# A fused four-layer kernel: work ahead of the first scores reordered, key splits moved, local attention tiles re-pipelined

### Which function is being tuned?

```python
x = x + xattn0(ctx, ctx, layernorm(x))          # 16 heads of 8, with relative positions
x = x + ffn0(layernorm(x))                      # fake-quantised, silu gate, inner width 352
x = x + xattn1(layernorm(x), ctx, ctx)          # 16 heads of 8
for l in range(2): x = local_layer(x)           # below

def cross attention 0:
    q, k, v = heads(queries @ Wq + bq), heads(keys @ Wk + bk), heads(values @ Wv + bv)
    energy = einsum('nqhd,nkhd->nhqk', q, k) + einsum('nqhd,qkhd->nhqk', q, rel)   # rel = rel_emb by distance
    energy = where(mask == 0, -1e20, energy)
    return (softmax(energy / sqrt(8)) @ v) * after_mask @ Wo + bo

def local_layer(x):                             # 8 heads of 64, window 64
    q, k, v = split(shift_token(x) @ wqkv, 3)
    q, k = l2norm(q) * q_scale, l2norm(k) * k_scale
    q, k = rotary_xpos(q, k)                    # q*cos*scale + rotate_half(q)*sin*scale, k likewise with /scale
    sim = where(mask, -max, 8 * q @ k^T)        # a block of 64 looks at itself and the block before it
    x = x + (softmax(sim) @ v) @ wo
    a, g = split(layernorm(shift_token(x)) @ w1 + b1, 2)
    return x + (a * gelu(g)) @ w2 + b2
```

### What does the change do?

In the first attention TensorE now projects keys 0, transposes the norm, projects queries 0, keys 1, queries 1, and makes the values last, into other banks (6 and 7 in place of 4 and 5); VectorE splits only keys 0 and queries 0 ahead of the loop. The copy of the values goes to chunk 2, the split of queries 1 from chunks 6-10 to 3-7, and the split of keys 1, in five steps, to chunks 8-12. The split of the second attention's keys 0 goes from ahead of the feed-forward norm to behind the quantisation of the hidden values, and their two copies on ScalarE behind the norm's root.

In the local layers the weighed values get banks 5 and 6, so the qkv product no longer waits for the division of the output. The row maximum is written negated in bfloat16, and two matmuls with the identity add it to the scores in PSUM; ScalarE takes the exponential from PSUM. The subtraction on VectorE goes away. VectorE rotates q and k straight from PSUM, without ScalarE's copy, and adds the two halves of the rotation itself in place of GpSimd. VectorE divides tile n-1 in iteration n, behind the maximum; the head norm of tile n+1 follows. TensorE transposes the probabilities before it projects the output of the tile before.

```diff
@@ -270,14 +270,14 @@
             project(w_x, A_WK, ctxT, 0, 0)
-            project(w_x, A_WK, ctxT, 1, 1)
-            values(0)
...
             pe.wait_ge(sem("yT"), 2)
-            for g in range(G):
-                pe.wait_ge(sem("proj"), g + 1)
-                project(w_x, A_WQ, YT, g, g)
+            project(w_x, A_WQ, YT, 0, 1)
+            project(w_x, A_WK, ctxT, 1, 2)
+            pe.wait_ge(sem("proj"), 2)
+            project(w_x, A_WQ, YT, 1, 1)
+            values(0)
@@ -285,6 +285,12 @@
                     pe.wait_ge(sem("expd"), c - 3)
+                if c == 0:
+                    pe.wait_ge(sem("st_set"), 2)
+                elif c == 2:
+                    pe.wait_ge(sem("proj"), 4)
+                elif c == NCH:
+                    pe.wait_ge(sem("st_set"), 3)
@@ -477,8 +485,7 @@
                         pe.wait_ge(sem("qkv_read"), b + n)
-                    if n >= 3:
-                        pe.wait_ge(sem("lo_norm"), b + n - 2)
+                        pe.wait_ge(sem("rotated"), b + n)
@@ -488,7 +495,7 @@
                     elif n >= 2:
-                        pe.wait_ge(sem("p_turned"), 2 * (b + n - 1))
+                        pe.wait_ge(sem("lo_norm"), b + n - 1)
@@ -499,7 +506,7 @@
                     if n >= 1:
-                        pe.wait_ge(sem("lless_max"), b + n)
+                        pe.wait_ge(sem("lexp"), b + n)
@@ -507,6 +514,13 @@
                     i.then_inc(sem("lscores"), 1)
+                def shift(n):
+                    pe.wait_ge(sem("lmax"), b + n + 1)
+                    for c in range(2):
+                        i = add(ps[:, 3 + c, :], ident_b[:, :],
+                                lneg[:, n % 2, 4 * c:4 * c + 4].rearrange("p (h o) -> p h o", o=1).to_broadcast([P, 4, P]))
+                    i.then_inc(sem("lshifted"), 1)
@@ -532,14 +546,12 @@
                 def weigh(n):
-                    pe.wait_ge(sem("qkv_read"), b + min(n + 3, NB))
-                    if n >= 1:
-                        pe.wait_ge(sem("lo_norm"), b + n)
+                    pe.wait_ge(sem("qkv_read"), b + n + 1)
...
                         s = 2 * (h % 4) + h // 4
-                        i = mm(ps[:, h // 4, 65 * (h % 4):65 * (h % 4 + 1)], P1[:, n % 2, P * h:P * (h + 1)],
+                        i = mm(ps[:, 5 + h // 4, 65 * (h % 4):65 * (h % 4 + 1)], P1[:, n % 2, P * h:P * (h + 1)],
@@ -548,15 +560,16 @@
                 for n in range(NB):
+                    shift(n)
...
                         turn_o(n - 1)
+                    turn_p(n)
...
                         project_o(n - 1)
-                    turn_p(n)
@@ -765,13 +785,12 @@
             split_stationary(w_x[:, A_REL:A_REL + 512], relA[:, :, :].rearrange("p g j -> p (g j)"),
-                             relB[:, :, :].rearrange("p g j -> p (g j)"), 512).then_inc(sem("st_set"), 1)
-            for g in range(G):
-                dve.wait_ge(sem("proj"), g + 1)
-                split_stationary(full[:, g, :], stA[:, g, :], stB[:, g, :], T).then_inc(sem("st_set"), 1)
-            dve.wait_ge(sem("st_set"), 3)
-            take_values(0)
-            dve.wait_ge(sem("proj"), 3)
+                             relB[:, :, :].rearrange("p g j -> p (g j)"), 512)
+            dve.wait_ge(sem("proj"), 1)
+            dve.wait_ge(sem("st_set"), 1)
+            split_stationary(full[:, 0, :], stA[:, 0, :], stB[:, 0, :], T)
+            dve.wait_ge(sem("proj"), 2)
+            dve.wait_ge(sem("st_set"), 2)
@@ -790,11 +809,16 @@
                     set_ring(c + RING - 1)
-                if 6 <= c < 11:
-                    if c == 6:
+                if c == 2:
+                    take_values(0)
+                if 3 <= c < 8:
+                    if c == 3:
...
                     settle()
-                    split_moving_step(full[:, 3, :], 1, c - 6)
+                    split_moving_step(full[:, 3, :], 1, c - 3)
+                if 8 <= c < 13:
+                    settle()
+                    split_stationary_step(full[:, 1, :], stA[:, 1, :], stB[:, 1, :], T, c - 8)
@@ -802,8 +826,6 @@
-            dve.wait_ge(sem("proj"), 5)
-            split_moving(full[:, 0, :])
@@ -841,6 +863,8 @@
                 quantise(HID0[0:r, t, :], ainv[0:r, 1:2], qtmp[0:r, t, :], hq[0:r, t, :], "hq" if t == 2 else None)
+            dve.wait_ge(sem("proj"), 5)
+            split_moving(full[:, 0, :])
@@ -902,30 +926,29 @@
                     dve.wait_ge(sem("squared"), b + n + 1)
-                    step(v.tensor_reduce(ss[:, :], SQ.rearrange("p (h j) -> p h j", j=LD), AX.X, ALU.add))
-                    settle()
-                    v.tensor_scalar(ss[:, :], ss[:, :], 1e-24, None, ALU.max).then_inc(sem("ss"), 1)
-                    u = heads(UQ[:, n % 2, :])
+                    u = ps[:, 0:2, :].rearrange("p s (h j) -> p s h j", h=LH)
                     tab = tabs[:, l, :, :, :].rearrange("p c s (o j) -> p c s o j", o=1)
-                    dve.wait_ge(sem("qkv_read"), b + n + 1)
...
                     step(v.tensor_tensor(heads(R[:, n % 2, :]), u, tab[:, 0].to_broadcast([P, 2, LH, LD]), ALU.mult))
-                    if b + n >= 1:
-                        dve.wait_ge(sem("rot_sum"), b + n)
...
                         .then_inc(sem("rotated"), 1)
+                    settle()
+                    dve.wait_ge(sem("rotated"), b + n + 1)
+                    step(v.tensor_tensor(R[:, n % 2, :], R[:, n % 2, :], T2, ALU.add))
+                    step(v.tensor_reduce(ss[:, :], SQ.rearrange("p (h j) -> p h j", j=LD), AX.X, ALU.add))
+                    settle()
+                    v.tensor_scalar(ss[:, :], ss[:, :], 1e-24, None, ALU.max).then_inc(sem("ss"), 1)
...
                     newton(ss[:, :], lr0[:, :], lnt, lr[:, :])
-                    dve.wait_ge(sem("rot_sum"), b + n + 1)
@@ -938,24 +961,10 @@
-                for n in range(NB):
-                    s = ps[:, 3:5, :].rearrange("p b (h k) -> p (b h) k", k=P)
-                    dve.wait_ge(sem("lscores"), b + n + 1)
-                    step(v.tensor_reduce(m1[:, n % 2, :], s, AX.X, ALU.max))
-                    settle()
-                    if n >= 2:
-                        dve.wait_ge(sem("pT_ps"), 2 * (b + n - 1))
-                    v.tensor_tensor(S1[:, n % 2, :].rearrange("p (h k) -> p h k", h=LH), s,
-                                    m1[:, n % 2, :].rearrange("p (h o) -> p h o", o=1).to_broadcast([P, LH, P]),
-                                    ALU.subtract).then_inc(sem("lless_max"), 1)
-                    if n + 2 < NB:
-                        rotate(n + 2)
-                    if n >= 1:
-                        add_output(n - 1)
+                def divide_output(n):
                     dve.wait_ge(sem("lo_ps"), b + n + 1)
-                    o = ps[:, 0:2, 0:260].rearrange("p b (h d) -> p b h d", h=4)
+                    o = ps[:, 5:7, 0:260].rearrange("p b (h d) -> p b h d", h=4)
@@ -963,8 +972,23 @@
                                     ALU.mult).then_inc(sem("lo_norm"), 1)
+                for n in range(NB):
+                    s = ps[:, 3:5, :].rearrange("p b (h k) -> p (b h) k", k=P)
+                    dve.wait_ge(sem("lscores"), b + n + 1)
+                    if n >= 2:
+                        dve.wait_ge(sem("lshifted"), b + n - 1)
+                    v.tensor_reduce(lneg[:, n % 2, :], s, AX.X, ALU.max, negate=True).then_inc(sem("lmax"), 1)
+                    if n >= 1:
+                        divide_output(n - 1)
+                    if 2 <= n + 1 < NB:
+                        unit_norm(n + 1)
                     if n + 2 < NB:
-                        unit_norm(n + 2)
+                        rotate(n + 2)
+                    if n >= 1:
+                        add_output(n - 1)
+                divide_output(NB - 1)
@@ -1052,13 +1076,13 @@
             take_output(0)
-            take_projection(4, w_x1, 0, 0, A_BQK + 2)
-            take_projection(5, w_x1, 1, 2, A_BQK + 3)
...
             norm_root(1)
+            take_projection(4, w_x1, 0, 0, A_BQK + 2)
+            take_projection(5, w_x1, 1, 2, A_BQK + 3)
@@ -1112,15 +1136,13 @@
-                def read_qkv(n):
+                def square(n):
                     act.wait_ge(sem("qkv_ps"), b + n + 1)
-                    qk = ps[:, 0:2, :].rearrange("p b c -> p (b c)")
...
                         act.wait_ge(sem("ss"), b + n)
-                    a(SQ, qk, ACT.Square).then_inc(sem("squared"), 1)
-                    if n >= 2:
-                        act.wait_ge(sem("rotated"), b + n - 1)
-                    step(a(UQ[:, n % 2, :], qk, ACT.Copy))
+                    a(SQ, ps[:, 0:2, :].rearrange("p b c -> p (b c)"), ACT.Square).then_inc(sem("squared"), 1)
+                def take_v(n):
@@ -1150,14 +1173,18 @@
                 for n in range(NB):
+                    act.wait_ge(sem("lshifted"), b + n + 1)
+                    if n >= 2:
+                        act.wait_ge(sem("pT_ps"), 2 * (b + n - 1))
```

(51 more changed lines are left out.)

### What did one profiled run look like?

One profiled execution on the slowest core, in us unless ns is written; L12 is line 12 of the kernel. 1 busy time (PEld: TensorE's weight loads), 2 busy tenths in 40 slices (PEclk: granted clock), 3 DMA queues, 4 the chain that ended last, 5 costly groups with the idle time before them and its releaser, 6 DMA issues.

```text
span 643.8 us, 10253 instructions
## 1 busy us (share of the span) xinstructions
PE 490.7 (76%) x4272; PEld 365.6 (57%) x4273; DVE 436.1 (68%) x826; ACT 224.2 (35%) x369; POOL 64.6 (10%) x34
## 2 busy tenths in 40 slices
PE   4389999999443778898767788766696787886757
PEld 2188999898212356677734555555253555655524
DVE  6989877952778889785257877662338667774243
ACT  2224333220431233335134433532344334542222
POOL 3300000000000400000011211110102111111020
PEclk9789999995755777789667988969596788986569
DMA  8100000010000000000000000000000000000000
GB/s 360 58 2 3 3 4 3 3 35 1 1 0 0 1 1 1 0 2 1 2 0 0 1 1 0 2 1 0 0 1 0 1 0 2 1 1 1 0 0 34
DMA packets 1485, 8.43 MB, mean 13 GB/s; under 512 B 160, under 2 KB 160, under 8 KB 1184
## 3 DMA queue, kind: packets, MB, share of 16 engines
q1 hardware_dynamic: 1440, 7.78, 3.1%
HBM read 7.26 MB, written 0.52 MB: 12 GB/s over the span
## 4 chain that ended last, share of the span: by engine, by line
PE 48%; DVE 34%; ACT 12%; issue 5%; DMA 1%; ACTq 0%; DVEq 0%
PE ps L231 11%; PE ps L483 7%; PE ps L328 5%; PE ps L577 4%; DVE blk L673 4%; PE ps L448 4%; PE ps L496 3%; PE ps L542 2%; DVE blk L915 2%; ACT PT L1158 2%; PE ps L435 2%; ACT blk L1123 2%; ACT blk L1120 2%; PE ps L584 2%; DVE stats L608 2%
## 5 line engine op out<-in xcount | busy, mean ns | idle before, releaser
L483 PE MATMUL ps<-w_f,full 128*128 128x512 f32 x96 | 61.4, 789 | 17.1 <-DVE blk L963 11.2
L1226 POOL TENSOR_TENSOR blk<-blk 128x1024 f32<-128x1024 f32 x16 | 37.5, 2343 | 213.5 <-DVE blk L921 213.5
L905 DVE TENSOR_REDUCE ss<-blk 128x16 f32<-128x1024 f32 x16 | 19.5, 1219 | 50.4 <-ACT blk L1120 50.4
L231 PE MATMUL ps<-blk,stA 128*128 128x64 bf16 (+1 forms) x576 | 49.7, 227 | 4.1 <-issue 4.1
L483 PEld LDWEIGHTS ps<-w_f,full 128*128 128x128 f32 x96 | 23.6, 264 | 45.4 <-issue 44.9
L1148 ACT ACTIVATE blk<-ps 128x512 f32<-128x512 f32 x16 | 9.6, 597 | 104.9 <-PE ps L496 104.9
L1046 ACT ACTIVATE St<-ps 128x512 f32<-128x512 f32 x32 | 19.1, 598 | 73.9 <-PE ps L231 73.9
L231 PEld LDWEIGHTS ps<-blk,stA 128*128 128x128 bf16 x576 | 34.8, 104 | 14.5 <-issue 8.4
L231 PE MATMUL ps<-blk,stB 128*128 128x64 bf16 (+1 forms) x288 | 39.7, 228 | 0.0
L328 PE MATMUL ps<-V,PT 128*64 128x9 f32 x512 | 37.8, 213 | 0.0
L542 PE MATMUL ps<-blk,PT 128*128 128x65 f32 x256 | 35.0, 295 | 3.5 <-ACT PT L1165 3.5
(11 more groups left out here) (196 smaller groups left out, 1089.6 us busy)
## 6 DMA issues: line engine op xcount, KB each, us to landing
w_f<-f_dram SPq DMA_DIRECT2D x2, 1689.0 KB, 13.6
w_x<-l_dram SPq DMA_DIRECT2D x1, 774.0 KB, 6.5
w_f<-ffn_dram SPq DMA_DIRECT2D x1, 561.0 KB, 8.2
w_f<-l_dram SPq DMA_DIRECT2D x1, 514.0 KB, 3.6
X<-x_dram SPq DMA_DIRECT2D x1, 512.0 KB, 3.6
ctxT<-ctxT_dram SPq DMA_DIRECT2D x1, 512.0 KB, 4.8
OT<-maskT_dram SPq DMA_DIRECT2D x1, 512.0 KB, 7.3
out_dram<-Z SPq DMA_DIRECT2D x1, 512.0 KB, 2.6
```

What stands on the lines that cost most here:

```text
L231: return mm(out, l, r, start=start, stop=False, skip_group_check=True)
L483: i = mm(ps[:, c, :], hT[:, n, :], W[:, F_QKV + 512 * c:F_QKV + 512 * (c + 1)], start=True, stop=True)
L905: step(v.tensor_reduce(ss[:, :], SQ.rearrange("p (h j) -> p h j", j=LD), AX.X, ALU.add))
L1226: g_.tensor_tensor(R[:, n % 2, :], R[:, n % 2, :], T2, ALU.add).then_inc(sem("rot_sum"), 1)
```

### How long did it take before?

| what | value |
|---|---|
| time, median of 3 (lowest to highest) | 645.08 us (642.61 to 645.52) |
| the profiled execution's own time / its span | 645.61 us / 643.8 us |
| busy, share of the span | TensorE 490.7 us (76%), VectorE 436.1 (68%), ScalarE 224.2 (35%), GpSimd 64.6 (10%) |
| chain that ended last, by engine | TensorE 48%, VectorE 34%, ScalarE 12%, issue 5%, DMA 1% |
| 27 to 60 us, chunks 0 to 9 of the first attention | TensorE 25.71 us busy, VectorE 30.09, ScalarE 10.57; granted clock 0.82 |
| 60 to 141 us, the later chunks | TensorE 79.72, VectorE 67.62, ScalarE 27.08; clock 0.98 |
| 323 to 450 us, attention of local layer 0 | TensorE 95.45, VectorE 84.49, ScalarE 52.46; clock 0.85 |
| 478 to 610 us, attention of local layer 1 | TensorE 100.97, VectorE 82.32, ScalarE 52.57; clock 0.80 |
| 379.8 to 393.6 us, one local tile | TensorE 11.17, VectorE 10.16, ScalarE 6.13, GpSimd 2.34; clock 0.88 |

### Did it help?

Run time went down by 5.9%.

The changed kernel takes 607.08 us (605.37 to 607.75), against 645.14 us before: a ratio of 0.9414, 95% interval 0.9383 to 0.9445. The profiled execution took 605.37 us, its span is 603.6 us.

A forecast was written before the change was run, and what follows sets the result against it. VectorE was taken to bound the first stage and set the pace of chunks 0 to 9, TensorE to be full from 60 us, and a ring to set local tiles; 645.1 - 1.7 - 4.2 - 15 = 624 us, 8 times in 10 612 to 635.

The forecast's parts named there:

- First attention, forecast 1.7 us: First attention: the loop starts about 5.6 us sooner, but only 1.7 us counts, moved to where TensorE is full.
- Feed-forward, forecast 4.2 us: Feed-forward: an earlier norm leaves 7 us, the moved key split gives back 2.8, net 4.2 us.
- 7 forecast: Feed-forward: norm begins at about 159.6 instead of 167.22; with weight transposes a little late, 7 us remain.
- 2.8 forecast: Feed-forward: the 4.4 us split sits where VectorE had waited 1.61 us for the down projection, giving back 2.8.
- Local tiles, forecast 15 us: Local layers: a tile falls from 13.80 to 12.7 us, 1.1 for each of 14 tiles, 15 us.
- this ring: Local tile: maximum 1.2, shift 0.6, qkv 4.3, square 1.0, rotation 2.6, addition 1.2, sum 1.4, output 0.3: 12.7 us.
- the alternative with a product of 3.2 us: Local tile: the same loop with qkv at 3.2 us, as elsewhere in the trace, takes 11.5 us; 12.7 was taken.
- Own banks remove that wait.: Local tile: own banks remove the qkv product's wait for the output division of the tile before, and VectorE's subtraction.
- The strongest other side, 649 us: Local tiles: in-order queue waits add 1.8 us, a tile takes 14.5, local layers lose 10, rest gives 6; slower 0.03.

### Why was the prediction wrong?

The forecast was 624 us, in a range of 612 to 635; the kernel takes 607.1. The direction was right, and so was the place, the tiles of the two local layers. The size was wrong, because the qkv product was counted at the length that it has at the low clock.

**First attention, forecast 1.7 us.** The second key split and the value copy leave the path ahead of the loop of scores, but come back in chunks that VectorE also limits, so most of the gain was expected to be lost again. This holds: the loop starts 5.5 us sooner (ring work at 26.02 in place of 31.50 us), but the stretch that TensorE fills begins only 2.4 us sooner (57.70 in place of 60.09).

**Feed-forward, forecast 4.2 us.** The norm no longer waits for the split of the second attention's keys and starts right behind the addition of the residual, 10.2 us sooner, of which 7.7 are this stage's (7 forecast). The split behind the quantisation gives back 2.1 (2.8 forecast), so 5.6 us are left. A kernel with all changes but those of the local layers took 635.0 us, 0.9866 of the time before (0.9800 to 0.9932), or 8.6 us less. That fits the sum of the two, though the second attention, whose code is the same, was 3.5 us shorter in its trace than before.

**Local tiles, forecast 15 us, measured 33: the step that failed.** A ring is a loop of steps, each released by the one before, that leads from one tile to the next and sets the time of a tile. The forecast named this ring: maximum, shift, qkv product, squares, rotation, addition, sum and output. It added it up with the product at its old 4.3 us, which gave 12.7 us a tile; the alternative with a product of 3.2 us, 11.5 a tile, was written down and set aside. The ring itself was right: in the trace VectorE's only wait in a tile is the one for the squares, and it then runs without a gap to the next maximum; TensorE's own queue, busy for 9.87 us, comes round at the same moment. But the product now takes 2.6 to 2.7 us, since TensorE has the full clock in every steady tile, and the tile takes 10.74 us. The mis-sized term is that product, 1.6 to 1.7 us a tile; the other terms were 0.3 to 0.4 us too long in sum, of which 0.1 is a slip, as the terms listed add up to 12.6. With 11.5 the forecast would have come to 607 us, partly by luck: it counts 14 equal tiles and 2.3 us for each, where the ten steady tiles fall by 3.0 us on average and the first tiles of a layer gain nothing.

**The main cause, in two parts.** Most of the gain is the ten steady tiles of the local layers: TensorE's clock no longer falls in them, and ScalarE's copy and other work have left the ring. A typical tile falls by 3.06 us, from 13.80 to 10.74. All ten took 137.0 us before and take 107.1 now, 29.9 of the local layers' 33. At the 12.61 us that an old tile took at full clock they would have taken 126.1, so by this estimate 10.9 us are the clock's and 19.0 the shorter ring's.

- *1.19 us of a typical tile is TensorE's granted clock.* Of the old kernel's ten steady tiles six ran at a clock of 0.88 and 13.7 to 14.0 us, one at 0.71 and 16.2, and three at 1.00 and 12.6. In a slow tile the ring ran from VectorE's division over the qkv product, 4.26 us long, and at full clock, with a product of 2.81 us, it no longer did. With six unread matmuls put into TensorE's wait for the division, and no dependence changed, the clock was 1.00 and the tile 12.62 us, and that kernel took 634.7 us, 0.985 of the time before (0.9781 to 0.9918). Conversely, with one more wait ahead of the product in the changed kernel, the clock fell to between 0.79 and 0.89 in three of four tiles in a row. The tile that kept 1.00 took 13.28 us, which is the price of the wait; the mean of the four was 14.8 and the kernel took 644.7 us: the whole gain was gone. The Trainium skill, in "TensorE: Matmul & The Clock Gate", section "A second HAM failure mode: psum-queue depth-cycling", says that frequent short idles between groups of matmuls can make the clock swing between its two levels. The traces here agree in part: with waits of 1.11 and 1.23 us in a tile the old kernel swung between 0.88 and 1.00 from tile to tile, and with 0.38 us of the first wait left it held 1.00; but with the banks alone changed it held 1.00 over waits of 1.42 and 1.23 us.
- *1.87 us is work taken out of the ring, which at full clock TensorE hardly took part in.* At full clock the old ring ran from VectorE's rotation over the division, the head norm and a group of transposes to ScalarE's exponential, squares, copy of q and k and value copy, and back: 12.61 us, of which TensorE held 1.11. With ScalarE's copy of q and k put back into the changed kernel a tile took 11.72 us and the kernel 616.7 us, so that copy is 0.98 of the 1.87. With the subtraction put back on VectorE a tile took 11.03 us and the kernel 608.0 us, so the exchange of the subtraction for the shift on TensorE is 0.29, net. If the parts add up, about 0.6 us is left for what was not tried alone, and whose shares are not shown: the value copy no longer ahead of the rotation, the exponential, head norm and transposes earlier in their queues, and the addition moved from GpSimd.

**"Own banks remove that wait."** They do: the product had waited for the division of the tile before, as the weighed values lay in banks 0 and 1 that it writes. But at full clock this does not shorten the ring. With the banks alone changed the product waited for nothing and a tile still took 12.61 us, TensorE waiting 1.42 us for the head norm instead. Against the old 13.80 us the banks give back what the low clock had cost and nothing more. The whole time of that kernel is not clear: 638.0 us, with one execution at 622.9. The Trainium skill, "PSUM — Partial Sum Buffer", section "PSUM bank collisions raise a hardware error", has the rule to guard PSUM with semaphores by bank and quadrant and not by address. No run here shows a collision, only the wait.

**The strongest other side, 649 us, "if waits in the in-order queues add 1.8 us".** Such waits did not come about, but a wait of this kind does cost as much: the one of up to 2.4 us that was added to the changed kernel brought it to 644.7 us.

How much the remaining stages gained or lost by chance is not settled: the second attention, with the same code, spans 110.4 us in the trace of the kernel with the copy put back, and 117.4 in that of the changed kernel. The granted clock there was 0.82 and 0.76, and TensorE was busy for 90.3 and 98.3 us; why it differed is not shown. So a stage difference of this size between two single traces says nothing of the change.

### What carries over to other kernels?

When a wait just ahead of long float32 matmuls goes away, price those matmuls at both clock levels, and ask which of them the new pipeline will have; a quick test is to fill the wait with matmuls that nobody reads. Then find the ring that remains at full clock by following the chain through one period: here it led through two in-order queues, and one 1 us copy on an engine that was busy for 6.1 of 12.6 us was worth more than the subtraction taken off VectorE, which was busy for 10.2. A removed wait shortens nothing if the ring does not run through it: here TensorE then waited for the head norm instead.

### What did the runs show of the hardware?

- In the chain of the changed kernel the same float32 product (three of 512 columns, six matmul records) took 2.59 us at a granted clock of 1.00, the full level of 2.4 GHz, and 5.47 us at 0.50, the level of 1.2 GHz. The slow ones are the second products of each local layer, behind a wait of 3.66 us.
- How long TensorE idled in a tile did not by itself settle its clock. With the banks alone changed it was busy for 9.68 of 12.61 us, waited 1.42 and 1.23 us, and had a clock of 1.00; the old kernel, with waits of 1.11 ahead of the product and 1.23 us, mostly had 0.88. The old kernel itself had three of ten steady tiles at 1.00 with the same waits, and a tile with a single wait of 1.79 us (the copy put back) had 1.00 too. What decides it was not isolated.
- In the kernel with the wait added, tiles with the same instructions ran from 13.28 to 16.06 us one after another.
